# A two-layer graph kernel: four more output units stored directly, the message phase five units later, and late sage gathers in halves

## The chip, the cores and the metric

One core of a Trainium2 chip runs the whole program. The metric is the device time in microseconds of one execution; lower is better.

## What is computed

N = 100000 nodes with 64 features and E = 25000 edges, sorted by `dst`. Two layers are added to `x`. `src` and `dst` play the parts of `rows` and `cols` below.

```
h = relu(layernorm(x))
q = h[src] @ Wq;  k, v = h[dst] @ Wk, h[dst] @ Wv          # 4 heads of 16
a = exp(clip(sum(q * k), -10, 10))
x = x + segment_sum(a / (segment_sum(a, src)[src] + 1e-8) * v, src)

h = relu(layernorm(x))
sage(h, Wl, b, Wr) = (segment_sum(h[src], dst) / max(count(dst), 1)) @ Wl + b + h @ Wr
g = relu(sage(h, W1l, b1, W1r))                            # 64 -> 128
x = x + sage(g, W2l, b2, W2r)                              # 128 -> 64
```

## The kernel before

The edges are cut into 49 batches (`ROUNDS`) of four tiles of 128 edges. Sums over edges that meet in one node are first made within a batch by matmuls with a matrix of equal keys (`same`), then added to a table in HBM by four indirect DMAs with addition, one for each tile. Two such scatters of different batches may touch the same row, so each scatter waits until the one before it has landed (`scattered`). All gathers and scatters are issued by POOL (GpSimd). The program has three stages.

**Attention.** For each batch POOL gathers rows of `x`, the sums are made and scattered into `att_sums`. Beside this, zeros are written to `agg_sums`, and the bias rows `b2` to those parts of `out` that later receive additions (`s_out`).

**Sage.** For each batch `i` POOL gathers four tiles of `att_sums` (into one of `NB` = 4 buffers), VectorE makes the node values after layer one and their deviations, ScalarE normalizes, PE sums, and `scatter_agg(i)` adds to `agg_sums`. POOL's order is: gather batch `i`, scatter batch `i - 4`; when the gathers are at an end, four scatters stand alone. Beside this, 49 chunks of nodes are read, updated and stored in `x1_dram`.

**Output.** The nodes are cut into 98 units (`UNITS`) of 128 x 8 rows. For each unit `s` SP loads its `x1` rows (`load_x1`, six units ahead) and its rows of `agg_sums` (`load_agg`, three ahead), 256 KB each; VectorE takes statistics and normalizes (`node_statistics`, `node_norm`), PE transposes and multiplies by the two layers of weights, and `output(s)` on VectorE adds the result to the unit (`y_read`). What happens then depends on the unit:

- the first `DIRECT` = 24 units are stored to `out` by SP, with the bias added by a small matmul;
- the next `KEPT` = 62 stay in SBUF, in 14 places (`PLACES`) of the early buffers and then in slots of the large buffer `big`;
- the last `LAST` = 12 stay in their x1 buffers (`area`).

The 49 message batches run beside the units, at those of `EDGE_AT`: batch 0 beside unit 21, batch 48 beside unit 80, eleven units in between without one. For a batch SP loads its row of keys (256 KB), VectorE makes `same16` (`equal`), PE and VectorE make the messages (`message`), PE sums them, VectorE writes the totals (`total`, L848) into one of four buffers, and POOL scatters them into `out`. In `total(i)` VectorE waits for the landing of scatter `i - 4`, whose buffer it takes. POOL first gathers 27 batches (`AHEAD`) of `agg_sums` for the messages, then waits for all direct stores (`direct_out`), then alternates a scatter with two gathers (half a batch) until batch 48 is gathered. The last five scatters stand alone. After the last has landed, the kept and the last units are added to `out`, two units (512 KB) in one indirect DMA with addition: 31 for the kept and 6 for the last.

SP's order in unit `s` is: direct store of unit `s - 1`, sums of unit `s + 3`, key row of the batch two further, x1 of unit `s + 6`. VectorE's is: `total` of a batch beside unit `s - 2`, statistics of unit `s + 2`, `output(s - 1)`, `message` of a batch beside `s - 1`, `equal` of one beside `s`, and `node_norm(s + 2)`.

Of the kernel before, what the change touches and what calls it, by code (L numbers as in the profile page):

```python
# [6 lines left out]
N, E, D, HEADS, HID = 100000, 25000, 64, 4, 128  # L7
# [3 lines left out]
TILES = 4  # L11
ROUNDS = COLS // TILES
# [14 lines left out]
NB = 4  # L27
LEAD = 3
EARLY = range(NB, 2 * NB + 1)
LATE = 3 * NB  # L30
ZW = TABLE * W // (ROUNDS * P)
ZA = TABLE * D // (ROUNDS * P)
assert COLS == ROUNDS * TILES and FULL + 1 == ROUNDS and FULL * CHUNK + TAIL * ROWS == N and (FULL + 1) * CHUNK <= TABLE
# [13 lines left out]

R8 = 8
UNITS = 2 * (FULL + 1)
DIRECT = 24  # L50
PLACES = 14
KEPT = ROUNDS - 1 + PLACES
LAST = UNITS - DIRECT - KEPT
NX = 12
X_AHEAD = 6
AHEAD = 27

SPREAD = 61
EDGE_AT = [DIRECT - 3 + e * SPREAD // ROUNDS for e in range(ROUNDS)]
assert DIRECT % 2 == KEPT % 2 == LAST % 2 == NX % 2 == PLACES % 2 == 0 and LAST <= NX and len(set(EDGE_AT)) == ROUNDS  # L60


def pieces(j):
# [3 lines left out]
def gnn_kernel(nc, x, src, dst, Wq, Wk, Wv, W1l, b1, W1r, W2l, b2, W2r, out):  # L67
# [5 lines left out]
    with ctx:  # L73
        def sb(name, shape, dt=fp32):
            return ctx.enter_context(nc.sbuf_tensor(name, shape, dt))
# [24 lines left out]
        def place(*shape):  # L100
            nonlocal taken
            n = math.prod(shape)
            taken += n
            assert taken <= PLACES * R8 * D
            names = "abc"[:len(shape)]
            return places[:, taken - n:taken].rearrange(f"p ({' '.join(names)}) -> p {' '.join(names)}", **dict(zip(names, shape))) \
                if len(shape) > 1 else places[:, taken - n:taken]

        got = [place(TILES * 2 * D) for _n in range(NB)]
        work = place(ZW)  # L110
        zeros = work[:, :]
# [31 lines left out]
        big = sb("big", [P, 2 * ROUNDS * TILES * D])  # L143
# [142 lines left out]
        def unit_of(t, u):  # L286
            return all_chunks_of(t)[u // 2][:, u % 2 * R8 * D:(u % 2 + 1) * R8 * D]

        def kept_at(t, n):
            if t < PLACES:  # L290
                return places[:, t * R8 * D:(t + n) * R8 * D]
            return big[:, (t - PLACES) * R8 * D:(t - PLACES + n) * R8 * D]

        def bcast(col, inner):
            return col.unsqueeze(len(col.shape)).broadcast_to([*col.shape, inner])
# [11 lines left out]
        def node_group(s, q):  # L307
            return 2 * s + len([a for a in EDGE_AT if a < s]) + q

        def edge_group(e):  # L310
            return 2 * (EDGE_AT[e] + 1) + e

        def edge_behind(s):
            return EDGE_AT.index(s) if s in EDGE_AT else None

# [10 lines left out]
        def _(sp):  # L326
# [24 lines left out]
            def load_lo_row(r):  # L351
                if r == 0:
                    sp.wait_ge(hist_done, HIST_ROUNDS)
                    sp.wait_ge(parts_out, 32)
                if r >= 2:
                    sp.wait_ge(lowT_ready, r - 1)
                w = FIND_TILES * P
                row = lo_dram.rearrange("c p -> (c p)")[r * w:(r + 1) * w].rearrange("(a n) -> a n", a=1)
                sp.dma_start(lo_row[r % 2], row.broadcast_to([P, w])).then_inc(lo_row_in[r % 2], 16)

            sp.dma_start(out[PAST:TABLE, :].rearrange("(p r) w -> p (r w)", r=ROWS - 2), zeros[0:(TABLE - PAST) // (ROWS - 2), 0:(ROWS - 2) * D]).then_inc(s_out, 16)
            sp.wait_ge(s_b2all, 1)
            begun = DIRECT
            for c in range(ROUNDS):
                sp.wait_ge(h_ready, min(c, ROUNDS - LEAD) + 1)
                sp.dma_start(agg_flat[c], zeros[:, 0:ZA]).then_inc(s_z1, 16)
                if 0 <= c - FIND_FROM + 1 < FINDS:
                    load_lo_row(c - FIND_FROM + 1)
                for u in range(begun, DIRECT + (UNITS - DIRECT) * (c + 1) // ROUNDS):
                    sp.dma_start(unit_of(out, u), b2all).then_inc(s_out, 16)  # L370
# [37 lines left out]
            def load_x1(s):  # L408
                if s >= NX:
                    if s - NX < DIRECT:  # L410
                        sp.wait_ge(direct_out[s % NX], 16 * (s // NX))
                    else:
                        sp.wait_ge(y_read, s - NX + 1)
                sp.dma_start(xa[s % NX].rearrange("p r d -> p (r d)"), unit_of(x1_dram, s)).then_inc(x1_in[s % NX], 16)
# [23 lines left out]
            for s in range(ALL):  # L438
# [7 lines left out]
                if s + X_AHEAD < ALL:  # L446
                    load_x1(s + X_AHEAD)
            sp.wait_ge(kept_out, 16 * KEPT // 2)
            for n in range(NX // 2):
                sp.wait_ge(last_out[n], 16 * len([s for s in range(DIRECT + KEPT, ALL) if s % NX == 2 * n]))  # L450
            sp.wait_ge(s_out, 16 * (UNITS + 1 - DIRECT))

        @block.gpsimd
        def _(pool):
# [17 lines left out]
            def after_waits():  # L472
                pool.sem_inc(waits_met, 1)

            def gather(to, table, row, s):
                pool.indirect_dma_start(out=to, out_offset=None, in_=table,  # L476
                                        in_offset=bass.IndirectOffsetOnAxis(ap=row, axis=0)).then_inc(s, 16)

            def scatter(b, table, row_of, values):
                pool.wait_ge(sums_ready, b + 1)  # L480
                if b < OUT:
                    pool.wait_ge(row_ready, b + 1)
                if b:
                    pool.wait_ge(scattered, 64 * b)
                after_waits()
                for j in range(TILES):
                    pool.indirect_dma_start(out=table, out_offset=bass.IndirectOffsetOnAxis(ap=row_of(j), axis=0),  # L487
                                            in_=values[:, j, :], in_offset=None, compute_op=ALU.add).then_inc(scattered, 16)
# [4 lines left out]
            def scatter_agg(i):  # L493
                scatter(SAGE + i, agg_sums, lambda j: dst_row[:, i, j:j + 1],
                        sums[(SAGE + i) % NB][:, 0:TILES * D].rearrange("p (t d) -> p t d", d=D))
# [20 lines left out]
            done = 1  # L516
            for i in range(EARLY.stop + 1, LATE + 1):
                for those in (range(0, 3), range(3, 6), range(6, 8)):
# [3 lines left out]
                    done += 1  # L522
            assert done == LATE + 1 - LEAD
            for i in range(LATE + 1, ROUNDS):
                pool.wait_ge(h_ready, i - NB + 1)
# [6 lines left out]

            pool.wait_ge(scattered, 64 * SAGE)
            pool.wait_ge(s_z1, 16 * ROUNDS)
            for i in range(ROUNDS):
                if i >= NB:
                    pool.wait_ge(he_ready, i - NB + 1)
                after_waits()
                for j in range(TILES):
                    gather(att_got[i % NB][:, j, :], att_sums, src_key[:, i, j:j + 1], got_att[i % NB])  # L540
                if i >= NB:
                    scatter_agg(i - NB)
            for i in range(ROUNDS - NB, ROUNDS):
                scatter_agg(i)

            def gather_agg(b, j):
                gather(cat_e[:, b, j, 0, :], agg_sums, src_key[:, b, j:j + 1], got_agg[b % 2])
# [25 lines left out]
            def add(c, of, s):  # L573
                pool.indirect_dma_start(out=out16, out_offset=bass.IndirectOffsetOnAxis(ap=chunk_row[:, c:c + 1], axis=0),
                                        in_=of, in_offset=None, compute_op=ALU.add).then_inc(s, 16)

            pool.wait_ge(s_mask, 6)
            pool.wait_ge(scattered, 64 * (OUT + ROUNDS))
            pool.wait_ge(y_read, DIRECT + KEPT)
            kept = 0  # L580
            for f in range(LAST // 2):
                for t in range(kept, KEPT // 2 * (f + 1) // (LAST // 2)):
                    add(DIRECT // 2 + t, kept_at(2 * t, 2), kept_out)
                    kept = t + 1
                s = DIRECT + KEPT + 2 * f
                pool.wait_ge(y_read, s + 2)
                after_waits()
                n = s % NX
                add(s // 2, area[:, n * HALF:(n + 2) * HALF], last_out[n // 2])
# [3 lines left out]
        def _(dve):  # L593
# [226 lines left out]
            def output(s):  # L820
                dve.wait_ge(w2_done, node_group(s, 1) + 1)
                own = xa[s % NX]
                to = kept_at(s - DIRECT, 1).rearrange("p (r d) -> p r d", d=D) if DIRECT <= s < DIRECT + KEPT else own
                V.tensor_tensor(to, own, Y[s % 2].rearrange("p (r d) -> p r d", d=D), ALU.add).then_inc(y_read, 1)  # L824
# [373 lines left out]
```

## Time and profile before

| | us |
|---|---|
| median of 3 runs | 2301.34 (2292.98 to 2309.58) |
| the profiled execution, its time | 2304.3 |
| its span | 2302.6 |
| POOL busy | 1761.2 (76%) |
| DVE busy | 1442.2 (63%) |
| PE busy | 1394.4 (61%) |
| ACT busy | 790.9 (34%) |

The stages can be told by POOL: it scatters into `att_sums` until 883 us, into `agg_sums` from 912 to 1519 us, gathers `agg_sums` from 1522 us, scatters into `out` from 1662 to 2190 us, and issues the last adds from 2194 to 2279 us. Busy shares over the whole span hide which of these a wait belongs to, so the stages are read one by one. A POOL instruction here is the issue of one indirect DMA; its landing is later.

### The profile page before, as it was taken

What the parts mean: (1) busy time and instruction counts of PE and PEld (TensorE: products, weight loads), DVE (VectorE), ACT (ScalarE), POOL (GpSimd) and SP (SyncE); (2) the same over time, 40 slices, a digit from 0 to 9 for tenths busy, and PEclk for the clock granted to TensorE, in tenths of its full rate; (3) what the DMA queues carried; (4) which work ended last, traced back from release to release, by engine and by line L of the source; (5) the groups of instructions that cost most, each with busy time, mean ns of one, the idle gap of its engine ahead of it and who ended that gap; (6) DMA issues with size and microseconds to landing.
All of it is one profiled execution on the core that took longest, in us unless ns stands there. A gap on an engine that the chain in (4) does not pass through costs nothing. (4 is left out here: it accounts for less than half of the span.)

```text
span 2302.6 us, 29032 instructions
## 1 busy us (share of the span) xinstructions
PE 1394.4 (61%) x7723; PEld 1064.3 (46%) x7723; DVE 1442.2 (63%) x6315; ACT 790.9 (34%) x2160; POOL 1761.2 (76%) x1425
## 2 busy tenths in 40 slices
PE   2466666666666662433333333349998788888862
PEld 1344444444444442433333333336776666666642
DVE  4375545556556654765656565648888778778760
ACT  3556552222222221322222222225554444444431
POOL 7778777777777777888888888777777777777682
PEclk9778777888898885555555555579999999889986
DMA  8944444444444445756565656456665555545599
GB/s 321 338 103 105 101 93 94 101 103 109 101 99 107 110 121 157 227 153 184 155 180 159 177 160 175 92 108 180 169 119 111 105 93 106 114 82 117 96 193 188
DMA packets 307939, 322.63 MB, mean 140 GB/s; under 512 B 210786, under 2 KB 215144, under 8 KB 307778
## 3 DMA queue, kind: packets, MB, share of 16 engines
q1 hardware_dynamic: 177986, 229.54, 30.5%
q0 software_dynamic: 115088, 65.25, 23.7%
q10 hardware_dynamic: 14704, 26.00, 3.4%
q8 instruction: 63, 1.03, 0.2%
q14 instruction: 98, 0.80, 0.1%
HBM read 175.74 MB, written 144.91 MB: 139 GB/s over the span
## 5 line engine op out<-in xcount | busy, mean ns | idle before, releaser
L1015 PE MATMUL bank<-parts,same 128*128 128x64 f32 x980 | 220.5, 422 | 396.7 <-DVE same L651 396.7
L476 POOL DMA_INDIRECT places<-in_x,places x352 | 342.2, 972 | 108.7 <-issue 100.6
L1015 PEld LDWEIGHTS bank<-parts,same 128*128 128x128 f32 x980 | 212.7, 331 | 404.5 <-ACT parts L971 404.5
L487 POOL DMA_INDIRECT out<-sums,dst_row x196 | 312.6, 1595 | 106.4 <-issue 103.7
L487 POOL DMA_INDIRECT agg_sums<-sums,dst_row x196 | 315.1, 1608 | 68.0 <-issue 58.5
L487 POOL DMA_INDIRECT att_sums<-sums,sum_row x196 | 309.7, 1580 | 68.8 <-issue 58.2
L1112 PE MATMUL bank<-catT,w 128*128 128x512 f32 x490 | 269.6, 633 | 23.0 <-ACT catT L990 20.3
L1125 PEld LDWEIGHTS bank<-w2r,gT 128*128 128x128 f32 x1568 | 212.1, 198 | 94.9 <-issue 80.9
L476 POOL DMA_INDIRECT places<-att_sums,src_key x196 | 191.0, 974 | 61.9 <-issue 51.5
L476 POOL DMA_INDIRECT big<-agg_sums,src_key x196 | 190.7, 973 | 61.9 <-issue 57.3
L667 DVE BATCH_NORM_STATS2 stats<-places 128x6 f32<-128x64 f32 x548 | 78.0, 211 | 246.3 <-DMA places<-in_x,places 246.3
L1057 PE MATMUL bank<-big 128*128 128x391 bf16 x392 | 150.5, 384 | 127.1 <-DVE big L739 123.9
L990 ACT ACTIVATE catT<-bank 128x512 f32<-128x512 f32 x245 | 144.7, 590 | 182.3 <-PE bank L1094 182.1
L1125 PE MATMUL bank<-w2r,gT 128*128 128x64 f32 x1568 | 205.5, 276 | 0.0
L651 DVE SCALAR_TENSOR_TENSOR same<-key_row,keys_f,bank 128x128 f32<-128x128 f32 (+3 forms) x392 | 190.8, 542 | 13.8 <-DMA key_row<-key_dram 13.5
L817 DVE TENSOR_SCALAR area<-area,rstd,shift 128x64 f32<-128x64 f32 x784 | 187.3, 341 | 3.6
L984 ACT ACTIVATE gT<-bank,b1c 128x512 f32<-128x512 f32 x245 | 167.8, 685 | 45.3 <-PE bank L1112 40.3
L1015 PE MATMUL bank<-places,same 128*128 128x68 f32 x980 | 139.6, 306 | 62.0 <-DVE places L707 62.0
L1043 PE MATMUL bank<-big 128*128 128x392 bf16 x392 | 107.6, 456 | 106.1 <-ACT big L933 82.6
L1094 PE MATMUL bank<-ident,area 128*128 128x128 f32 x784 | 125.9, 286 | 72.4 <-DMA area<-agg_sums 37.2
L1015 PEld LDWEIGHTS bank<-places,same 128*128 128x128 f32 x980 | 132.8, 219 | 70.9 <-DVE places L707 70.7
L779 DVE TENSOR_SCALAR z_inv<-places 128x16 f32<-128x16 f32 x49 | 10.9, 222 | 232.5 <-DMA places<-att_sums,src_key 232.5
(140 smaller groups left out, 2781.0 us busy)
## 6 DMA issues: line engine op xcount, KB each, us to landing
att_sums<-places SPq DMA_DIRECT2D x49, 552.5 KB, 17.3
area<-att_sums SPq DMA_DIRECT2D x49, 544.0 KB, 4.5
agg_sums<-places SPq DMA_DIRECT2D x49, 520.0 KB, 3.0
key_row<-key_dram ACTq DMA_DIRECT2D x98, 256.0 KB, 4.6
x_dram<-area SPq DMA_DIRECT2D x49, 512.0 KB, 2.8
area<-x_dram SPq DMA_DIRECT2D x98, 256.0 KB, 4.6
area<-agg_sums SPq DMA_DIRECT2D x98, 256.0 KB, 4.6
area<-in_x SPq DMA_DIRECT2D x48, 512.0 KB, 3.3
```

Of the source, the lines that this page charges most:

```text
L476: pool.indirect_dma_start(out=to, out_offset=None, in_=table, in_offset=bass.IndirectOffsetOnAxis(ap=row, axis=0)).then_inc(s, 16)
L487: pool.indirect_dma_start(out=table, out_offset=bass.IndirectOffsetOnAxis(ap=row_of(j), axis=0), in_=values[:, j, :], in_offset=None, comp ...
L651: ins = V.scalar_tensor_tensor(out=same[b % 2][:, pieces(j):pieces(j + 1)], in0=key_row[b % 2][:, 0:w], scalar=keys_f[:, b, j:j + 1], in1= ...
L817: ins = V.tensor_scalar(cat[s % NB][:, r, 1, :], xa[s % NX][:, r, :], rstd[:, r:r + 1], shift[:, r:r + 1], ALU.mult, ALU.add)
L984: A.activation(gT[g % 2][:], G[g % 2], ACT.Relu, bias=b1c[:, 0:1]).then_inc(g_ready, 1)
L990: A.activation(catT[g % 2][:], CATT[:, g % 2, :], ACT.Relu).then_inc(catT_copied, 1)
L1015: ins = T.matmul(to[:, i * width:(i + 1) * width], same[b % 2][:, pieces(j) + i * P:pieces(j) + (i + 1) * P], values[:, j, :], start=(j == ...
L1043: ins = T.matmul(HIST[:, h, 0:HI + 1], low[i % 2][:, t, h * P:(h + 1) * P], high[i % 2][:, t, :], start=(c == 0), stop=(c == COLS - 1))
L1057: T.matmul(HIST[:, c % 2, 0:HI], one, hist_hi[:, h, :], start=(h == 0), stop=False)
L1094: ins = T.transpose(CATT[:, g % 2, t * P:(t + 1) * P], of(t), ident[:])
L1112: T.matmul(G[g % 2], w1[:], catT[g % 2][:], start=True, stop=True).then_inc(g_done, 1)
L1125: ins = T.matmul(to[:, o:o + D], gT[g % 2][:, t * P:(t + 1) * P], w2r[:], start=not direct, stop=not direct or (q == 1 and t == 3))
```

## The change

`DIRECT` goes from 24 to 28. Of the 14 early places only `USED` = 10 hold kept units, so `KEPT` is 58, and `LAST` stays 12: there are 29 + 6 adds at the end, and 70 fills of `out` with the bias rather than 74. `EDGE_AT` becomes 26 + 57e // 49: batch 0 stands beside unit 26, batch 48 beside unit 81, and seven units in between have none. Batch 0 is 2 units ahead of the end of the direct ones, where it was 3.

In the sage stage the gathers of the last four batches (`THIN`) are issued by halves of two tiles. In POOL's order they now stand ahead of the scatters of batches 41 to 46, in these numbers of halves: 1, 1, 2, 1, 1, 2. The scatters of batches 47 and 48 (`BARE` = 2) stand alone.

```
-DIRECT = 24
+THIN, BARE = 4, 2
+DIRECT = 28
 PLACES = 14
-KEPT = ROUNDS - 1 + PLACES
+USED = 10
+KEPT = ROUNDS - 1 + USED
-SPREAD = 61
-EDGE_AT = [DIRECT - 3 + e * SPREAD // ROUNDS for e in range(ROUNDS)]
+SPREAD = 57
+EDGE_AT = [DIRECT - 2 + e * SPREAD // ROUNDS for e in range(ROUNDS)]

         def kept_at(t, n):
-            if t < PLACES:
+            if t < USED:
                 return places[:, t * R8 * D:(t + n) * R8 * D]
-            return big[:, (t - PLACES) * R8 * D:(t - PLACES + n) * R8 * D]
+            return big[:, (t - USED) * R8 * D:(t - USED + n) * R8 * D]

-            for i in range(ROUNDS):
-                if i >= NB:
+            def gather_att(i, those=range(TILES)):
+                if i >= NB and 0 in those:
                     pool.wait_ge(he_ready, i - NB + 1)
                 after_waits()
-                for j in range(TILES):
+                for j in those:
                     gather(att_got[i % NB][:, j, :], att_sums, src_key[:, i, j:j + 1], got_att[i % NB])
+
+            for i in range(ROUNDS - THIN):
+                gather_att(i)
                 if i >= NB:
                     scatter_agg(i - NB)
-            for i in range(ROUNDS - NB, ROUNDS):
-                scatter_agg(i)
+            late = [(i, a) for i in range(ROUNDS - THIN, ROUNDS) for a in range(2)]
+            for r in range(THIN + NB):
+                for i, a in late[len(late) * r // (THIN + NB - BARE):len(late) * (r + 1) // (THIN + NB - BARE)]:
+                    gather_att(i, range(2 * a, 2 * a + 2))
+                scatter_agg(ROUNDS - THIN - NB + r)
```

## Rows read from the trace of the kernel before

**Rows 1.** Windows: busy time (count) of each engine, granted clock, DMA share, GB/s

```profile
core 0: us, PE busy (x) PEld busy (x) DVE busy (x) ACT busy (x) POOL busy (x), PEclk, DMA share, GB/s
...
1740.00:2143.00 403.00, 339.14 (x2177) 261.85 (x2175) 318.92 (x1354) 173.79 (x347) 309.71 (x222) 0.91 0.55 104
...
2194.00:2296.00 102.00, 46.09 (x248) 34.50 (x247) 31.10 (x156) 24.10 (x49) 57.72 (x37) 0.72 1.06 207
```

**Rows 2.** Line L848, the totals: idle before it, and who waited for it

```profile
  DMA out<-sums,dst_row: 76.5, 20
...
  POOL out L487: 1.5, 5
```

**Rows 3.** The page's groups of instructions, scatters and gathers of the output stage

```profile
L487 POOL DMA_INDIRECT out<-sums,dst_row x196 | 312.6, 1595 | 106.4 <-issue 103.7
...
L476 POOL DMA_INDIRECT big<-agg_sums,src_key x196 | 190.7, 973 | 61.9 <-issue 57.3
```

**Rows 4.** Timeline of POOL, sage's end: start, duration, instruction, idle before it

```profile
1431.38 1.01 POOL L476 DMA_INDIRECT places<-att_sums,src_key  x1 [0.30 <-issue]
...
1484.85 1.55 POOL L487 DMA_INDIRECT agg_sums<-sums,dst_row  x1 [2.41 <-DMA agg_sums<-sums,dst_row]
...
1522.28 1.01 POOL L476 DMA_INDIRECT big<-agg_sums,src_key  x1 [1.81 <-DMA agg_sums<-sums,dst_row]
```

**Rows 5.** Timeline, batch 48 of sage: first VectorE instruction; then the copied sums

```profile
1476.09 0.18 DVE L779 TENSOR_SCALAR z_inv<-places 128x16 f32<-128x16 f32 x1 [5.14 <-DMA places<-att_sums,src_key]
...
1488.17 0.37 ACT L896 COPY sums<-bank 128x256 f32<-128x256 f32 x1 [4.36 <-PE bank L1015]
```

**Rows 6.** Timeline, output of units 0, 21, 23, total 0, and scatter 0

```profile
1533.64 0.69 DVE L824 TENSOR_TENSOR area<-area,bank 128x512 f32<-128x512 f32 x1 [2.30 <-PE bank L1125]
...
1641.26 0.68 DVE L824 TENSOR_TENSOR area<-area,bank 128x512 f32<-128x512 f32 x1
...
1647.09 0.95 DVE L848 TENSOR_REDUCE sums<-bank 128x256 f32<-128x768 f32 x1
...
1657.52 0.68 DVE L824 TENSOR_TENSOR area<-area,bank 128x512 f32<-128x512 f32 x1
...
1661.98 1.63 POOL L487 DMA_INDIRECT out<-sums,dst_row  x1 [4.18 <-issue]
```

**Rows 7.** Timeline, scatters 2 and 3, and the key row issued between

```profile
1684.42 1.62 POOL L487 DMA_INDIRECT out<-sums,dst_row  x1 [0.59 <-issue]
...
1690.14 0.32 SPq L424 DMA_DIRECT2D key_row<-key_dram  x1
...
1696.86 1.62 POOL L487 DMA_INDIRECT out<-sums,dst_row  x1 [2.59 <-issue]
```

**Rows 8.** The same for scatters 13 and 14

```profile
1804.09 1.63 POOL L487 DMA_INDIRECT out<-sums,dst_row  x1 [0.30 <-issue]
...
1807.36 0.32 SPq L424 DMA_DIRECT2D key_row<-key_dram  x1
...
1814.67 1.81 POOL L487 DMA_INDIRECT out<-sums,dst_row  x1 [0.73 <-issue]
```

**Rows 9.** Timeline: totals 18 and 19, a key row, scatters 16 and 40

```profile
1824.88 0.95 DVE L848 TENSOR_REDUCE sums<-bank 128x256 f32<-128x768 f32 x1
...
1830.92 0.32 SPq L424 DMA_DIRECT2D key_row<-key_dram  x1
...
1837.83 0.96 DVE L848 TENSOR_REDUCE sums<-bank 128x256 f32<-128x768 f32 x1 [4.95 <-DMA out<-sums,dst_row]
...
1838.55 1.63 POOL L487 DMA_INDIRECT out<-sums,dst_row  x1 [3.51 <-issue]
...
2102.47 1.64 POOL L487 DMA_INDIRECT out<-sums,dst_row  x1 [2.64 <-issue]
```

**Rows 10.** Timeline of POOL: scatter 48, and the first add

```profile
2184.95 1.55 POOL L487 DMA_INDIRECT out<-sums,dst_row  x1 [3.61 <-issue]
...
2194.40 1.55 POOL L574 DMA_INDIRECT out<-places,chunk_row  x1 [2.29 <-issue]
```

More of the change, by code:

```diff
@@ L56 @@
 AHEAD = 27
-SPREAD = 61
-EDGE_AT = [DIRECT - 3 + e * SPREAD // ROUNDS for e in range(ROUNDS)]
-assert DIRECT % 2 == KEPT % 2 == LAST % 2 == NX % 2 == PLACES % 2 == 0 and LAST <= NX and len(set(EDGE_AT)) == ROUNDS
+SPREAD = 57
+EDGE_AT = [DIRECT - 2 + e * SPREAD // ROUNDS for e in range(ROUNDS)]
+assert DIRECT % 2 == KEPT % 2 == LAST % 2 == NX % 2 == USED % 2 == 0 and USED <= PLACES and LAST <= NX and len(set(EDGE_AT)) == ROUNDS
 def pieces(j):
```

## The prediction

> **What bounds the kernel now.** I read the profile from the end backwards. The windows by stage come first [rows 1]. From about 2194 us to 2296 us the DMA engines are fully busy (share 1.06, 207 GB/s), and PE and DVE have under half of the time to do. That last stretch is bound by bytes. In the long stretch before it (1740 to 2143 us) nothing reads full: PE 84%, DVE 79%, POOL 77%, DMA 55%. Such a stretch is a ring of waits, and the waits of one instruction say which. The DVE line that makes the totals (L848) stood idle 76.5 us, in 20 places, until a scatter into `out` had landed, and POOL stood only 1.5 us for those totals [rows 2]. So POOL's chain sets the pace here: four scatters issued, two gathers issued, the four scatters landed, the next round. Since a total may only overwrite a buffer that was scattered four rounds ago, VectorE, and with it the units and their loads, is tied to the landings.
>
> In the sage stage POOL is bound in the same way. With four gathers between two scatters its issue time is the whole period. In the last four rounds nothing stands between the scatters, and each waits 2.4 us for the landing of the one before [rows 4].
>
> **Sage, by halves.** From the gathers of batch 45 (1431.38 us) to the first gather of the next stage (1522.28 us) POOL needs 90.9 us: sixteen gathers, eight scatters of four, and four bare waits, of 2.41 us in the row [rows 4]. The change issues the same things, with two bare waits in place of four. Two gathers cover 2.9 us, the landing takes 2.4 us, so each covered wait falls from about 2.37 to the 0.30 us that stands between any two issues: 2 x 2.07 = 4.1 us less. What is late next? Batch 48 is gathered two scatters later than before. From DVE's start on a landed batch to its sums takes 1488.54 - 1476.09 = 12.5 us [rows 5]. Between its last gather and scatter 48 there are two whole rounds of 9.5 us, so it holds with some 5 us to spare; nothing queued on POOL waits for it. The four more increments of a semaphore on POOL I cost at nothing; if they showed, they would be part of the 0.30 us gaps. Against the gain: a round with two gathers has less cover than one with four if a load hits its landing. The bounds are 4.1 us less and, if two landings come 2 us late, nothing. I take 4.1 less.
>
> **The later first scatter.** All direct stores must have landed before the first scatter into `out`. A unit in this stretch takes (1641.26 - 1533.64) / 21 = 5.12 us without a message batch. Before, the first batch stands beside unit 21, unit 23 ends at 1657.52 us, and scatter 0 starts 4.46 us later [rows 6]. In the changed kernel the first batch is beside unit 26: unit 26 ends at 1641.26 + 5 x 5.12 = 1666.9 us. Unit 27 has a batch beside it and takes 8.4 us (the step from unit 21 to 22: total 0 at 1647.09 us lies inside it): 1675.3 us. Scatter 0 then starts at 1679.7 us, 17.7 us later. POOL has nothing to hide this with, as its 27 early batches are gathered by 1658 us: the 4.2 us idle becomes 22 us. I expect this term to within 2 us. The four added stores on SP's queue (0.34 us each, ahead of the next loads), the four small bias matmuls and the four fills of `out` saved in the first stage are hidden, since 24 units already run in this way at 5.1 us.
>
> **The rounds between scatter 0 and 48.** They take 2184.95 - 1661.98 = 523 us, 10.9 each [rows 6, 10]. A round that meets nothing takes four scatter issues and two gather issues, each with a gap of 0.30 us: 4 x (1.60 + 0.30) + 2 x (0.97 + 0.30) = 10.14 us [rows 3]. What lengthens some of them is where the loads fall. SP issues the key row, the x1 unit and the sums unit together, 768 KB. With the key row issued 3.3 us into a round the next scatter waited 0.73 us, 0.43 over the usual gap [rows 8]. With it 5.7 us in, it waited 2.59 us, 2.29 over [rows 7]: the loads move just when the fourth scatter should land. Where a unit without a batch is in between, five loads go together and the round takes 12.6 to 13.5 us (waits of 2.64 and 3.51 us) [rows 9]. From scatter 16 to scatter 40 the rounds repeat in fours, with one such in each; the mean is (2102.47 - 1838.55) / 24 = 11.00 us, and with 12.9 for the long one the other three have 31.1 us together [rows 9].
>
> The change has 7 units without a batch inside the message phase where there were 11 (57 steps for 49 batches, where there were 61), so the pattern repeats every 6.1 rounds. The extra 2.1 rounds of a cycle are ones in which VectorE has no lag left and starts each total at a landing. The total of batch 18 is such a one: it starts at 1824.88 us, and the key row goes out 6.0 us later [rows 9]. After a late landing the total starts 0.7 us before POOL's next round (1837.83 against 1838.55 us), so in every such round the loads go out 6.0 - 0.7 = 5.3 to 5.4 us in, which delays the next landing, which again sets the next loads. Nothing moves them out of this place until a unit without a batch comes. Their price is not in the trace as such. The bounds are 10.3 us (they cost nothing) and 12.4 us (the row at 5.7). On the line between the rows at 3.3 and 5.7 a burst at 5.4 gives 12.2; since the row at 5.7 had a late sums load of the round before with it, I take 12.0. The cycle is then (44.0 + 2.125 x 12.0) / 6.125 = 11.35 us a round, 0.35 more than now; at 10.3 it is 10.76, 0.24 less; at 12.4 it is 11.49, 0.49 more. VectorE catches up by about round 7, so 37 rounds count, to scatter 44: +13.0 us, between -9 and +18. The last four rounds have no gathers in either kernel.
>
> The Trainium skill (DMA: Bandwidth & Descriptors, "Queues, rings and completion order") says that each DMA engine takes turns between the queues that have work, packet by packet. By that rule a scatter would not stand behind three loads of another queue, and the tied rounds would go at the free price, which makes 2297 us, the first rival. The trace does not agree so far: the round in [rows 7] waited 2.29 us.
>
> **The tail.** After scatter 48 lands (9.4 us after its start) 37 adds of 512 KB go out [rows 10], and the bytes take the time. Two adds less are 2 x 0.524 MB / 207 GB/s = 5.1 us. The last batch now stands beside unit 81 in place of 80, one unit nearer to the end; and with VectorE tied to the landings to the last, scatter 48 can start up to 4 us later after its total than now. So 1 to 1.8 units more have been loaded when the adds begin; 1.4 x 0.524 MB is 3.5 us. Together 8.6 us less, between 5 and 10. If the loads did not move, the sum is 3.5 us worse. Keeping units in 10 places rather than 14 adds no wait: unit 38 is still the first that goes into the large buffer.
>
> **Sum.** -4.1 + 17.7 + 13.0 - 8.6 = +18.0 us. The profiled execution has a span of 2302.6 us and took 2304.3 us, 3.0 over the median of 2301.3 us. So the changed kernel would profile at 2322 and have a median of 2319 us.
>
> **Rivals.** (1) The tied rounds are free, as three loads on SP's queue and a scatter on POOL's can move side by side: -4.1 + 17.7 - 9 - 8.6 = -4, so 2297 us. For it: the rounds of 10.3 us beside bursts at 1 to 3 us; against it: [rows 7]. (2) The collisions cost their full price and POOL's chain pays everywhere, which is slower: 12.4 us or more a tied round, five-load rounds of 13.5 us, and landings of the two-gather rounds in sage late as well. 0 + 17.7 + 18 - 6 = +30, so 2331 us. It decides from a mean round of about 11.45 us on. For it: the row of 13.5 us. (3) The other loads disturb nothing at all once VectorE has slack, and all gathered rounds take 10.25 us: 44 x 10.25 + 41.5 = 492.5, 30.5 less than now; -4.1 + 17.7 - 30.5 - 8.6 = -25, so 2276 us. Against it: every fourth round of the trace. (4) The change doesn't do what it says: the last units, not bytes, gate the last adds, and the tail gives nothing back: +26.6 us, 2328 us. Against it: DMA is full to 2296 us.
>
> **How the numbers follow.** The forecast has 0.45, rival 1 and what lies between it and the forecast 0.25, rivals 2 and 4 together 0.23, rival 3 0.07. The range from 2294 to 2334 us leaves out rival 3 and the ends of the others. A measurement here tells 1% (23 us) from no change. Faster by over 1% is rival 3: 0.07. Slower by over 1% (above 2324 us) is most of rivals 2 and 4 and a fifth of the forecast: 0.28. The rest, 0.65, is no change.
>
> **What would show it.** In the changed profile: the last two sage scatters alone have a 2.4 us wait; the first scatter into `out` starts about 157.5 us after the stage's first gather, in place of 139.7; the idle time of L848 is well over 76.5 us (the same work beside a longer POOL chain); rounds between scatters 16 and 40 repeat in sixes, with three of the six at 12 us or more; 35 adds, and some 99 us from the first of them to the end in place of 108. The forecast is wrong if the tied rounds take 10.3 us, or if their bursts fall elsewhere than 5 to 6 us in.

## The result: slower by 1.0%

The changed kernel takes 2325.08 us (median of 4 runs, 2319.72 to 2329.35); the kernel before, on the same chip, 2297.16 us (4 runs, 2286.53 to 2309.58). The ratio is 1.0098, with a 95% interval from 1.0066 to 1.0130. The forecast was 2319 us, in a range from 2294 to 2334 us.

The profiled execution has a span of 2318.0 us and took 2319.7 us. Against the 2302.6 us of before it is 15.4 us longer, which is less than the 22 us that the ratio makes: it is the fastest of the four runs. Where the 15.4 us lie can be read off POOL's starts, in both traces:

| stretch, us | before | after | moved | forecast |
|---|---|---|---|---|
| start to gathers of sage batch 45 | 1431.4 | 1435.2 | +3.8 | 0 |
| from there to the output stage's first gather | 90.9 | 87.5 | -3.4 | -4.1 |
| to scatter 0 | 139.7 | 157.7 | +18.0 | +17.7 |
| scatter 0 to scatter 48 | 523.0 | 526.5 | +3.5 | +13.0 |
| scatter 48 to the end | 117.6 | 111.1 | -6.5 | -8.6 |

### The profile page after: what moved, and what is told of

It is laid out like the page before. It is cut to its first block and busy times, and to the rows that moved or that the text cites. A ratio compares the mean times of both kernels' runs of the same rounds, so it can differ in the third digit from the quotient of the medians.

```text
span 2318.0 us, 29042 instructions
## 1 busy us (share of the span) xinstructions
PE 1401.9 (60%) x7727; PEld 1065.5 (46%) x7727; DVE 1445.2 (62%) x6315; ACT 789.8 (34%) x2160; POOL 1762.4 (76%) x1423
## 5 line engine op out<-in xcount | busy, mean ns | idle before, releaser
L660 DVE SCALAR_TENSOR_TENSOR same<-key_row,keys_f,bank 128x128 f32<-128x128 f32 (+3 forms) x392 | 190.8, 541 | 13.5 <-DMA key_row<-key_dram 13.2
L788 DVE TENSOR_SCALAR z_inv<-places 128x16 f32<-128x16 f32 x49 | 12.4, 253 | 249.0 <-DMA places<-att_sums,src_key 249.0
```

What stands on the lines that cost most here:

```text
L660: ins = V.scalar_tensor_tensor(out=same[b % 2][:, pieces(j):pieces(j + 1)], in0=key_row[b % 2][:, 0:w], scalar=keys_f[:, b, j:j + 1], in1= ...
```

## The profile after

The windows of the round stretch and of the tail, which answer to [rows 1]:

```profile
core 0: us, PE busy (x) PEld busy (x) DVE busy (x) ACT busy (x) POOL busy (x), PEclk, DMA share, GB/s
1765.00:2160.00 395.00, 328.78 (x2040) 251.72 (x2039) 297.27 (x1242) 160.94 (x321) 297.59 (x213) 0.89 0.54 99
2217.00:2312.00 95.00, 37.71 (x217) 28.04 (x216) 26.74 (x131) 21.14 (x43) 54.61 (x35) 0.73 1.06 206
```

VectorE is down to 75% in the rounds and no engine is up: more waiting, not more work. The tail is bound by bytes as before, with 35 adds for 37.

What VectorE's totals (L857, once L848) waited for, as in [rows 2]:

```profile
  DMA out<-sums,dst_row: 82.1, 23
  PE bank L1155: 9.8, 1
```

There are 23 waits for a landing where there were 20. "Well over 76.5 us" was too much said.

POOL's timeline at sage's end: gathers of batch 45, scatters 47 and 48, the next stage [rows 4]:

```profile
1435.16 1.02 POOL L479 DMA_INDIRECT places<-att_sums,src_key  x1 [0.30 <-issue]
...
1504.06 1.55 POOL L490 DMA_INDIRECT agg_sums<-sums,dst_row  x1 [2.49 <-DVE dst_row L672]
...
1513.69 1.55 POOL L490 DMA_INDIRECT agg_sums<-sums,dst_row  x1 [2.50 <-DMA agg_sums<-sums,dst_row]
...
1522.67 1.01 POOL L479 DMA_INDIRECT big<-agg_sums,src_key  x1 [1.86 <-DMA agg_sums<-sums,dst_row]
```

Only these two scatters wait, 2.5 us each. The view puts the first wait down to `dst_row` (L672), but what the program waits for there is the landing of scatter 46 (`scattered`), as for the second. Every other one starts 0.30 us after a gather.

Units 26 and 27 on VectorE, which answer to [rows 6], came at 1667.20 and 1676.19 us (1666.9 and 1675.3 forecast):

```profile
1667.20 0.68 DVE L833 TENSOR_TENSOR area<-area,bank 128x512 f32<-128x512 f32 x1
...
1676.19 0.68 DVE L833 TENSOR_TENSOR area<-area,bank 128x512 f32<-128x512 f32 x1
```

Now the rounds that the trace of before did not have. The timeline of VectorE's totals, SP's key rows and POOL's first scatter issues, rounds 17 to 20:

```profile
1861.14 0.95 DVE L857 TENSOR_REDUCE sums<-bank 128x256 f32<-128x768 f32 x1
1861.33 1.63 POOL L490 DMA_INDIRECT out<-sums,dst_row  x1 [0.30 <-issue]
...
1867.19 0.32 SPq L427 DMA_DIRECT2D key_row<-key_dram  x1
...
1873.10 0.96 DVE L857 TENSOR_REDUCE sums<-bank 128x256 f32<-128x768 f32 x1 [3.95 <-DMA out<-sums,dst_row]
1873.83 1.62 POOL L490 DMA_INDIRECT out<-sums,dst_row  x1 [2.50 <-issue]
...
1879.01 0.32 SPq L427 DMA_DIRECT2D key_row<-key_dram  x1
...
1885.09 0.96 DVE L857 TENSOR_REDUCE sums<-bank 128x256 f32<-128x768 f32 x1 [4.12 <-DMA out<-sums,dst_row]
1885.81 1.62 POOL L490 DMA_INDIRECT out<-sums,dst_row  x1 [2.09 <-issue]
...
1890.99 0.32 SPq L427 DMA_DIRECT2D key_row<-key_dram  x1
...
1897.48 1.63 POOL L490 DMA_INDIRECT out<-sums,dst_row  x1 [1.79 <-issue]
```

Read it as a loop. The total starts at a landing (1873.10 us), 0.7 us before POOL's next round; VectorE makes messages and masks; 5.9 us after the total, and 5.2 us into the round, the key row and two unit loads go out; the round's fourth scatter lands late; the next total starts at that landing. Rounds 17, 18 and 19 take 12.5, 12.0 and 11.7 us. From round 14 on the pattern repeats in sixes, as forecast: three rounds of mostly 10.2 to 10.7 us, then three that are mostly of 11.7 us and more. The sign was to be three of the six at 12 us or more; of the three, one or two reach it. The mean from scatter 16 to 40 is (2121.93 - 1850.97) / 24 = 11.29 us, for 11.00 before and 11.35 forecast [rows 9].

## The experiments

Each timed run has the kernel before beside it on the same chip. The medians of the kernel before were 2304.6 us for e1 to e4, 2309.2 us for e5 to e8 and 2303.3 us for e9 to e12, so runs of different groups are compared by their ratios, or by their traces.

**e1, e2: the two parts of the change by themselves.** e1 has the new sage order (and `THIN, BARE`) in the kernel before. e2 has the changed constants, with the sage order of before:

```
-            for i in range(ROUNDS - THIN):
-                gather_att(i)
...
+            for i in range(ROUNDS):
+                if i >= NB:
+                    pool.wait_ge(he_ready, i - NB + 1)
+                after_waits()
+                for j in range(TILES):
+                    gather(att_got[i % NB][:, j, :], att_sums, src_key[:, i, j:j + 1], got_att[i % NB])
+                if i >= NB:
+                    scatter_agg(i - NB)
+            for i in range(ROUNDS - NB, ROUNDS):
+                scatter_agg(i)
```

> The kernel before with the sage gathers by halves alone. Theory: from the first gather of batch 45 to the first gather of the output stage 87.5 us as in the changed kernel (90.9 before), nothing moves in the output stage, so 3 to 4 us less in the profile and a ratio of 0.998 to 0.999, which the timing can hardly tell from 1. Rival (the halves leave landings uncovered or make the last sums late elsewhere): the stretch stays near 90.9 us.

> The changed kernel with the sage order of before: 28 direct units and messages from unit 26 on. Theory: scatter 0 starts 157.7 us after the stage's first gather (139.7 before), rounds 16 to 40 repeat in sixes with a mean near 11.3 us, the tail is 6 to 8 us shorter, so a profile 17 to 20 us over the kernel before and a ratio near 1.008 to 1.012. Rival (the two parts work against each other): the ratio differs from that of the changed kernel by more than 0.003 beyond the 0.0015 that sage is worth.

e1: 2299.67 us, ratio 0.9986 (0.9953 to 1.0019): no difference that timing can tell. In the trace the stretch is 1518.43 - 1431.60 = 86.8 us, 4.1 us shorter, the forecast to the tenth:

```profile
1431.60 1.01 POOL L477 DMA_INDIRECT places<-att_sums,src_key  x1 [0.30 <-issue]
...
1518.43 1.01 POOL L477 DMA_INDIRECT big<-agg_sums,src_key  x1 [1.82 <-DMA agg_sums<-sums,dst_row]
```

e2: 2325.16 us, ratio 1.0101 (1.0041 to 1.0162). Scatter 0 starts 158.1 us after the first gather, the mean round is 11.31 us, scatter 48 comes 530.1 us after scatter 0, and the tail takes 110.3 us. The units are the whole loss. Nothing shows that the two parts work on each other, but the interval is several times wider than the 0.0015 that sage is worth, so timing can't exclude it.

**e3: the spacing of the batches by itself,** in the kernel before.

```
-SPREAD = 61
+SPREAD = 57
```

> The kernel before with the message batches 57 steps apart in place of 61, so beside units 21 to 76, and nothing else. Theory (fewer units without a batch mean more tied rounds): scatter 0 stays at 139.7 us after the stage's first gather, the rounds from 16 to 40 repeat in sixes at about 11.3 us in place of 11.0, and scatter 48 starts 3 to 10 us later than in the kernel before; the tail is 2 to 5 us shorter as more units are done. Ratio 1.000 to 1.003. Rival (the loss of the change is all in the late start; fewer units between the batches help): rounds at or under 10.9 us and a time 3 us or more below the kernel before.

2344.21 us, ratio 1.0180 (1.0119 to 1.0241). The rounds did what the theory says: scatter 0 at 140.6 us, a mean of 11.39 us, the pattern of six. But from scatter 0 to scatter 48 it takes 17.3 us longer than before, where I had said up to 10, and the tail grew where I had said that it shrinks. POOL's timeline says why (scatter 48, its last issue, the first add):

```profile
2206.05 1.55 POOL L487 DMA_INDIRECT out<-sums,dst_row  x1 [3.92 <-issue]
...
2211.65 1.57 POOL L487 DMA_INDIRECT out<-sums,dst_row  x1 [0.30 <-issue]
2222.28 1.55 POOL L574 DMA_INDIRECT out<-places,chunk_row  x1 [9.07 <-DVE big L824]
```

With the last batch beside unit 76, 21 units are left, and the first add waits for a unit and not for the scatters. While VectorE is tied to the landings, the units beside it are tied too. So the spacing costs twice: in the rounds, and in the units left over.

**e4: the loads held back.** In the changed kernel SP waits for one more thing before it issues a group of loads: the landing of the scatter that is under way.

```
                 sp.wait_ge(same_done, b - 1)
+                if i - 5 >= 0:
+                    sp.wait_ge(scattered, 64 * (OUT + i - 4))
```

> The changed kernel, but SP holds each batch's group of loads (key row, x1, sums) until the scatter that is under way has landed. Theory (the loads that move as the fourth scatter lands make the landing late): the tied rounds of 12 to 14 us fall to 10.2 to 10.6, the mean of rounds 16 to 40 to 10.4 or less, scatter 48 starts 25 to 40 us sooner, and the time is 20 to 35 us less than that of the changed kernel, 0.99 to 1.00 of the kernel before. Rival (landings are late by nature in tied rounds, or the loads are then too late for the units): rounds stay at 11.3 us or grow, and the time is that of the changed kernel or more.

2286.73 us, ratio 0.9928 (0.9900 to 0.9956): 38 us under e2 in the same group, which has the changed units, neither the hold nor the new sage order, and 18 us under the kernel before. Against the changed kernel itself the spans are 2285.1 and 2318.0 us, 33 us less; its profile is the fastest of its four runs. Scatters and key rows, in POOL's and SP's timeline of the same rounds as above:

```profile
1852.92 1.63 POOL L492 DMA_INDIRECT out<-sums,dst_row  x1 [0.30 <-issue]
...
1863.06 1.62 POOL L492 DMA_INDIRECT out<-sums,dst_row  x1 [0.30 <-issue]
...
1872.01 0.32 SPq L429 DMA_DIRECT2D key_row<-key_dram  x1
...
1873.22 1.66 POOL L492 DMA_INDIRECT out<-sums,dst_row  x1 [0.30 <-issue]
...
1882.28 0.32 SPq L429 DMA_DIRECT2D key_row<-key_dram  x1
...
1883.52 1.63 POOL L492 DMA_INDIRECT out<-sums,dst_row  x1 [0.30 <-issue]
```

The key row goes out at the landing, 9 us into a round, and the loads move while the next scatter's first pieces are being issued. In these rounds, and in nearly all others, the scatter then starts 0.30 us after the last gather. The mean round is 10.26 us, and scatter 48 comes 490.7 us after scatter 0 in place of 526.5.

**e10, e11: all rounds tied, without and with the hold.** In the changed kernel (and in e4) the batches stand beside 49 units in a row.

```
-SPREAD = 57
+SPREAD = 49
```

> The changed kernel with the batches beside 49 units in a row, 26 to 74. Theory (a tied round puts its loads about 5.2 us into the next, and so keeps itself going): from about round 6 on all rounds with gathers take 12.0 us, with the key row issued 5.2 us in, and none takes 10.2; 44 rounds need some 520 us, scatter 48 starts 550 to 570 us after scatter 0, and since 23 units are left behind the last batch the end is at 2350 to 2390 us. Rival (the price needs the five loads beside a unit without a batch): rounds near 10.3 us and scatter 48 490 to 500 us after scatter 0.

> The same with the hold of the loads. Theory: VectorE is tied to the landings in every round as in the run without the hold, but the loads move elsewhere, so 10.2 to 10.3 us a round, scatter 48 starts 488 to 493 us after scatter 0, and the end is at 2290 to 2315 us, 60 to 75 us sooner. Rival (a tied VectorE is slow whatever moves): 11.5 us a round or more.

e10 (one profile): span 2382.1 us. The loop keeps itself going: from round 5 to round 41 each key row goes out 5.1 to 5.8 us into its round, the total of each starts at a landing, and the mean from scatter 16 to 40 is (2153.81 - 1865.26) / 24 = 12.02 us; rounds of 10.2 us are gone but for one of 10.4. Scatter 48 comes 561.5 us after scatter 0. This is the price that the prediction had to take between two rows, and put at 12.0. It is a mean: most of these rounds take 11.2 to 12.4 us, the longest 13.5, and that of 10.4 is looked at with e8. POOL and SP in it:

```profile
1888.86 1.62 POOL L490 DMA_INDIRECT out<-sums,dst_row  x1 [2.35 <-issue]
...
1900.06 1.62 POOL L490 DMA_INDIRECT out<-sums,dst_row  x1 [1.30 <-issue]
...
1905.24 0.32 SPq L427 DMA_DIRECT2D key_row<-key_dram  x1
...
1912.27 1.63 POOL L490 DMA_INDIRECT out<-sums,dst_row  x1 [2.34 <-issue]
...
1917.45 0.32 SPq L427 DMA_DIRECT2D key_row<-key_dram  x1
...
1924.36 1.63 POOL L490 DMA_INDIRECT out<-sums,dst_row  x1 [2.20 <-issue]
```

e11 (one profile): span 2317.8 us, 64 us less. The mean round is 10.25 us and scatter 48 comes 491.0 us after scatter 0, as forecast; the end is 3 us past my bound, as the first add starts 31 us after scatter 48 and POOL stands idle for 24 of them, waiting for units. Before its totals VectorE waits 155.4 us for landings in e10, but not at all in e11. Here I was wrong in more than a detail: with the hold VectorE is no longer tied at the totals, since the loads pace it, so e11 doesn't try the rival that a tied VectorE is slow. e8 does, below. The row of e10:

```profile
  DMA out<-sums,dst_row: 155.4, 38
```

**e8: the key row left free,** and only the two unit loads behind it held: the same two lines, after the key row's issue in place of before it.

> The changed kernel in which SP issues the key row as before and holds only the x1 and sums loads behind it until the scatter under way has landed. Theory (what delays the landing is the bytes that move then): in a tied round one load of 256 KB in place of three, some 0.3 to 1 us late in place of 2, so the mean of rounds 16 to 40 is 10.4 to 10.8 us, and the time 10 to 28 us under the changed kernel. Rival (any load in that place costs the full 2 us): 11.3 us a round, as in the changed kernel; or (the hold works by taking VectorE out of step, not by bytes): as e4, 10.3 us.

2287.45 us, ratio 0.9908 (0.9887 to 0.9930), a mean round of 10.26 us. It doesn't tell what I made it for. With the hold in that place the loads of the later rounds slid to the landing (x1 some 1.3 us, sums 0.9 us and most key rows 0.4 us ahead of the next round's start, the other key rows early in it), so no single load stood in the critical place. Only round 0 has that case, with a key row alone 7.0 us in: it was 1.0 us longer than a free one (a wait of 1.33 us), where three or more loads from 7.0 us on made it 1.5 to 1.9 us longer, in the changed kernel and the one before.

It does settle the other rival. VectorE waited for a landing at 15 totals of e8:

```profile
  DMA out<-sums,dst_row: 34.6, 15
```

The 15 rounds that ended with these landings took 10.15 to 10.34 us, with no load issued between 4 and 8 us in. So a VectorE in step with the landings costs nothing by itself; the place of the loads does.

For the share of the bytes the other traces have three chance cases. In the seven without the hold, 109 of the rounds from scatter 1 to scatter 44 have their key row 5.1 to 6.3 us in. The three shortest of them (10.36 us in e10, 10.49 in the changed kernel, 10.66 in e2) are just the three in which the issue of the x1 load took 1.5 to 2.1 us in place of 0.43, and the sums load went out 7.7 us in or later. POOL and SP in that of e10:

```profile
1782.54 1.63 POOL L490 DMA_INDIRECT out<-sums,dst_row  x1 [2.11 <-issue]
...
1787.73 0.32 SPq L427 DMA_DIRECT2D key_row<-key_dram  x1
1788.10 2.08 SPq L417 DMA_DIRECT2D area<-x_dram  x1
...
1790.22 0.43 SPq L422 DMA_DIRECT2D area<-agg_sums  x1
...
1792.90 1.62 POOL L490 DMA_INDIRECT out<-sums,dst_row  x1 [0.46 <-issue]
```

A key row 5.2 us in, with most of the other bytes later, cost 0.2 us here where all three loads cost 1.9. That speaks for bytes and against a full price for any load in that place. But nobody set these cases: why those issues took so long is open, and a run with one load alone in the place is still missing.

**e5, e6, e7: what the late start costs once the rounds are clean.** e5 is the kernel before with the hold, e6 has the new sage order as well, e7 is e4 with

```
-AHEAD = 27
+AHEAD = 31
```

> The kernel before with the hold of the loads alone. Theory: all 44 rounds with gathers take 10.2 to 10.3 us, so scatter 48 starts 30 to 33 us sooner than in the kernel before; the tail grows by up to 10 us as fewer units are done when the adds begin; 22 to 30 us less, ratio 0.987 to 0.991. Rival (the hold helps only where VectorE has the slack of the changed kernel): rounds stay at 10.8 us or more and the ratio is over 0.995.

> The kernel before with the sage gathers by halves and the hold. Theory: 3 to 4 us less than with the hold alone, about 2272 to 2278 us, and 10 to 14 us less than the changed kernel with the hold: with no collisions left, the change's units cost 18 us of late start against 5 to 8 us of tail. Ratio 0.985 to 0.990. Rival (the loss of the change lay in the rounds alone, the late start is made up): no difference to the changed kernel with the hold, 0.993.

> The changed kernel with the hold, and 31 batches gathered ahead of the first scatter in place of 27, to fill the 22 us that POOL stands idle there. Theory (that idle time is bare): scatter 0 starts at 158 us after the stage's first gather as before, eight rounds lose their two gathers and take 9.5 to 9.7 us in place of 10.26, so scatter 48 starts 4 to 6 us sooner and the time falls by 3 to 6 us. Rival (rounds without gathers are open to landings made late by unit loads, 10.2 to 10.8 us): nothing gained, within 2 us.

e5: 2283.51 us, ratio 0.9905 (0.9876 to 0.9933), mean round 10.27 us, scatter 48 490.3 us after scatter 0, 32.7 us sooner than before. e6: 2278.03 us, 0.9877 (0.9821 to 0.9933). Between e6 and e4 lie only the changed units, with their 57 steps for 61: in the traces e4 has scatter 0 16.8 us later (158.1 for 141.3), 1.1 us less in the rounds, and a tail of 116.0 us for 122.7. With sage and the stages ahead the spans are 2285.1 and 2274.7 us: four more direct units and the closer batches cost 17 us in front and give 7 us back behind. The two ratios point the same way, though their intervals overlap.

e7: 2281.29 us, 0.9897 (0.9840 to 0.9954), in the profiles 7.2 us under e4 (2277.9 for 2285.1), though the intervals of the two ratios overlap. The gain is a little over the forecast, and not for the reason given. Scatter 48 comes 2.8 us sooner, not 4 to 6, because some rounds without gathers are lengthened by unit loads; 4.6 us more come from the tail.

**e9: the changed kernel with 61 steps.**

```
-SPREAD = 57
+SPREAD = 61
```

> The changed kernel with the message batches 61 steps apart as before, so beside units 26 to 85. Theory: scatter 0 still starts 157.7 us after the stage's first gather, rounds repeat in fours again with a mean near 11.0 us, scatter 48 starts 3 to 8 us sooner than in the changed kernel, and the time is 3 to 10 us less, ratio 1.001 to 1.007. Rival (the spacing is not what lengthens the rounds): 11.3 us, and the time of the changed kernel.

2303.96 us, ratio 1.0010 (0.9978 to 1.0042), 0.9% under the changed kernel. The pattern of four is back, and the tail is 106.3 us for 111.1. But the profiled run, at 2317.2 us one of the slowest of ten (2291.7 to 2319.7), had long rounds at its beginning (80.2 us for the first seven, 74.8 in the changed kernel), a mean of 11.19 us, and 529.1 us in all, 2.6 us more than the changed kernel where I had said 3 to 8 less. The gain is in the timing; that it comes from shorter rounds is not shown by this trace.

**e12: the best found.** e6 with

```
-SPREAD = 61
+SPREAD = 65
```

> The kernel before with the sage gathers by halves, the hold, and the batches 65 steps apart (units 21 to 84), the best so far with VectorE's slack used for four more units beside the scatters. Theory: rounds stay at 10.3 us, since VectorE needs about 9.4 us for one; more units are done when the adds begin, so the pause of the DMA engines before the last adds goes and the time is 3 to 8 us under the run with 61 steps, ratio 0.982 to 0.988. Rival (VectorE becomes the bound with more units between the batches): rounds of 10.5 us or more and no gain.

2264.58 us, ratio 0.9856 (0.9810 to 0.9903). The rounds stay at 10.28 us, and more units are done when the adds begin. The windows of the tail, first of e6, then of e12:

```profile
2180.00:2210.00 30.00, 13.14 (x67) 9.82 (x65) 13.72 (x76) 7.29 (x16) 25.02 (x16) 0.73 1.07 212
...
2230.00:2260.00 30.00, 13.60 (x74) 10.36 (x74) 2.06 (x3) 5.83 (x9) 12.24 (x8) 0.73 0.99 184
```

```profile
2180.00:2210.00 30.00, 5.80 (x41) 4.63 (x39) 1.38 (x2) 2.66 (x4) 25.13 (x17) 0.62 1.06 211
...
2230.00:2260.00 30.00, 0.00 (x0) 0.00 (x0) 0.00 (x0) 0.00 (x0) 0.00 (x0) 0.50 0.90 177
```

From 2230 us on PE still works on the last units in e6 and on nothing in e12. In e6 one add waits 30 us for a unit; in e12 every add but the first starts 0.30 us after the one before:

```profile
2245.63 1.56 POOL L583 DMA_INDIRECT out<-area,chunk_row  x1 [30.34 <-DVE area L833]
```

The DMA engines are not idle in that wait (share 1.07 from 2214 to 2245 us), as they load the last units. So what e12 saves is mainly bytes still to be loaded when the adds begin, and the pause of the engines that I had named is some 2 us (share 0.62 from 2245 to 2250 us). From scatter 48 to the end e12 takes 112.1 us and e6 122.7. The gain over e6 is 13.7 us in the profile, more than the 3 to 8 forecast; the ratios make 5 us, and their intervals overlap.

## Why the prediction was right, point by point

- **POOL's chain sets the pace** of the round stretch: shown. Moving the loads alone (e4, e5) takes 33 to 36 us out between scatter 0 and scatter 48, with the work unchanged, and what is left up to scatter 45 is nearly all POOL's issues with gaps of 0.30 us.
- **Sage, -4.1 us**: measured -4.1 us in e1 and -3.4 us in the changed kernel. The batch that comes later was not late for its scatter. Right.
- **Late first scatter, +17.7 us**: +18.0 us. Nothing hid it. Right.
- **Rounds, +13.0 us**: the mechanism was right and so was the price (12.0 forecast, a mean of 12.02 in e10, where all rounds have it; as it was chosen by judgement between 10.3 and 12.4, so close a hit is luck). The row that it was worked out from was not quite what it was taken for: total 18 follows work of VectorE and not a landing, as its line has no wait. True tied rounds have the key row 5.9 us after the total, for 6.0. The size for the profiled run was off: +3.5 us. The step that failed is "VectorE catches up by about round 7, so 37 rounds count". VectorE is held at the landings round after round only from round 12 on, here and in e2. By the forecast rounds 7 to 16 were to give 3.2 us, rounds 16 to 40 8.4 and the rest 1.4. Measured are -6.0 us from scatter 0 to 16 (170.6 for 176.6), +7.0 from 16 to 40 and +2.5 from 40 to 48. Batch 0 is now 2 units ahead of the end of the direct ones, not 3, so total 0 starts 6.8 us ahead of scatter 0 in place of 14.9. That this lead sets the early rounds is not shown: with the same 6.8 us the first sixteen rounds took 175.3 us in e2 and 178.1 in e9. The other profiled run of the same units, e2, has +7.1 us in all. So of the 13 us the profiles show 3.5 to 7; how much the unprofiled runs have is not seen, but their ratio is 7 us larger than the profile's difference.
- **Tail, -8.6 us**: -6.5 us. From the first add to the end it is 7.9 us less (100.3 for 108.2), but the adds began 10.8 us after scatter 48's start in place of 9.5, behind a landing made late by unit loads. That more units would be done held here (unit 86 stands 3.6 us ahead of scatter 48, where it stood with it), but as a rule it is wrong: e3 shows that the units after the last batch can be what the adds wait for.
- **The sum**: the rounds gave 9.5 us less than forecast, the tail 2.1, sage 0.7 and the late start 0.3 us more, and 3.8 us came from the stages ahead, where the change only takes four fills away. Those 3.8 us are within the play of single runs: over the fourteen profiles the gathers of batch 45 begin between 1430.8 and 1435.2 us. That the profile came within 2.6 us of the forecast (+15.4 for +18.0) is in part luck, as a miss of 9.5 us in the rounds met 6.9 us the other way.
- **Rival 1**, tied rounds at 10.3 us: refuted by e10 for rounds whose loads go out together. The Trainium skill's rule that an engine takes turns between queues (DMA: Bandwidth & Descriptors, "Queues, rings and completion order") may hold, but it doesn't make the collision free. The same section says that the write that raises a semaphore lands only after every earlier write of that DMA engine, across its queues. By that, a scatter's semaphore would wait for writes of loads started before its end. The late landings fit it; no run here tells it from plain sharing of the engines.
- **Rival 2**, full price everywhere: the median of 2325 us lies halfway between the forecast and its end of 2331 us, so the time alone doesn't decide. The mean round of 11.29 us does, as it stays under the 11.45 from which this rival was to hold, and sage kept its gain. Some rounds with five loads did cost more than its 13.5 us, up to 14.3. **Rival 3** needed the hold to come about: the rounds of e4 take 10.26 us, for its 10.25. **Rival 4**: the adds did give time back. Before, two adds waited 7.9 and 10.0 us for units while the DMA engines stayed full (share 1.07 from 2230 to 2275 us); in the changed kernel no add waits for a unit.

## What to carry to other kernels

Where one queue waits for each landing before its next issue, look at what else is put on the DMA engines at the end of each of its rounds, and move that traffic by a wait on the landing itself. An engine with slack is no safe neighbour: once it runs into the back of the chain it is locked in step with it, and its loads fall on the same place in every round. Before more work is put in front of a chain that is the bound, see what can run beside that part: here POOL stood idle for 22 us, and the bytes saved at the end paid 7 of the 17.

## What the runs showed that I had not expected

- The hold takes away most of the run-to-run spread. The kernel before runs from 2285.8 to 2314.6 us over all groups. With the hold it is 2281.4 to 2289.6 us in ten runs of e4, 2282.2 to 2286.9 us in eight of e5, and 2262.8 to 2266.4 us in four of e12. Collisions alone don't make the spread: e2 and e3, with more of them than the kernel before, keep within 7.2 us in four runs each. Why is open.
- 768 KB of loads issued 5.2 us into a round make a round some 1.9 us longer (12.02 for 10.14). The landing of the four 32 KB pieces is later by more than that: the shortest rounds without gathers take 9.5 us from start to start, so some 2.5 us, of which 0.6 hide behind the two gathers. Issued at the landing itself they cost 0.1 us (10.26).
